# Windowed attention with one matmul per head on 64x32 tiles, keys and values stored without zero blocks, and a new instruction order on every engine

**Profile.** One profiled execution on the slowest core, in us unless ns is written; L12 is line 12 of the kernel. 1 busy time (PEld: TensorE's weight loads), 2 busy tenths in 40 slices (PEclk: granted clock), 3 DMA queues, 4 the chain that ended last, 5 costly groups with the idle time before them and its releaser, 6 DMA issues.

```text
span 458.0 us, 11570 instructions; the slowest of 8 cores (454.4 to 458.0 us)
## 1 busy us (share of the span) xinstructions
PE 401.0 (88%) x4372; PEld 326.0 (71%) x4391; DVE 341.4 (75%) x769; ACT 319.4 (70%) x574; POOL 323.1 (71%) x255
## 2 busy tenths in 40 slices
PE   2967679799989989999999999999999999998774
PEld 2645468587677768777787787877878778786663
DVE  4797794768788757878879788797886888867432
ACT  2661123668697858779787787887878978678642
POOL 6599373786969966696976969769688696567100
PEclk9967575999999989999999999999999999999887
DMA  7952614141534435452465533635336235142200
GB/s 185 264 208 63 219 60 80 44 96 50 136 92 95 119 79 146 180 140 81 107 154 172 139 99 102 185 133 134 114 113 172 93 69 139 48 94 89 52 0 17
DMA packets 24245, 52.22 MB, mean 114 GB/s; under 512 B 2784, under 2 KB 7072, under 8 KB 24192
## 3 DMA queue, kind: packets, MB, share of 16 engines
q1 hardware_dynamic: 24192, 51.50, 40.6%
HBM read 41.07 MB, written 10.42 MB: 112 GB/s over the span
## 4 chain that ended last, share of the span: by engine, by line
PE 73%; ACT 10%; DVE 8%; issue 3%; POOL 2%; DMA 2%; SPq 1%; POOLq 0%; DVEq 0%; ACTq 0%
PE ps L937 16%; PE ps L952 15%; PE ps L1005 9%; PE ps L1050 8%; PE ps L1070 8%; PE ps L1109 6%; ACT pr L682 4%; PE ps L1118 3%; ACT vs L629 2%; PE ps L1078 2%; DMA tr<-in_x 2%; PE ps L994 1%; PE ps L1083 1%; ACT tr L545 1%; ACT kT L670 1%
## 5 line engine op out<-in xcount | busy, mean ns | idle before, releaser
L1431 DVE TENSOR_TENSOR tr<-ps,tabl 128x1024 f32<-128x1024 f32 x76 | 91.3, 1222 | 38.8 <-ACT sq L624 38.8
L428 POOL TENSOR_TENSOR u<-u,rn 128x1024 f32<-128x1024 f32 x38 | 71.6, 1906 | 64.4 <-DVE rn L1198 64.4
L409 POOL TENSOR_TENSOR u<-tr 128x512 f32<-128x512 f32 x76 | 96.1, 1279 | 12.4 <-DVE tr L1431 12.4
L624 ACT ACTIVATE sq<-ps 128x512 f32<-128x512 f32 x76 | 45.4, 599 | 46.8 <-PE ps L937 44.8
L937 PE MATMUL ps<-whi,xs 128*128 128x512 f32 x228 | 73.3, 403 | 0.0
L937 PE MATMUL ps<-wlo,xs 128*128 128x512 f32 x114 | 53.5, 469 | 1.6 <-DVE xs L1403 1.5
L937 PEld LDWEIGHTS ps<-whi,xs 128*128 128x128 f32 x228 | 44.7, 196 | 7.2
L676 ACT ACT_TABLE_LOAD x38 | 48.8, 1283 | 0.7
L421 POOL TENSOR_TENSOR sq<-sq 128x1024 f32<-128x1024 f32 x19 | 45.1, 2372 | 2.6 <-ACT sq L624 2.6
L670 ACT ACTIVATE kT<-ps 64x512 f32<-64x512 f32 x76 | 44.8, 589 | 2.2 <-PE ps L952 0.8
L1005 PE MATMUL ps<-kT,qT 128*32 128x128 f32 x1216 | 42.3, 281 | 2.9 <-ACT kT L647 1.7
(11 more groups left out here) (202 smaller groups left out, 824.7 us busy)
## 6 DMA issues: line engine op xcount, KB each, us to landing
vf<-v_scratch SPq DMA_DIRECT2D x76, 256.0 KB, 5.4
v_scratch<-vs SPq DMA_DIRECT2D x19, 512.0 KB, 2.7
wraw<-in_wqkv SPq DMA_DIRECT2D x18, 512.0 KB, 7.3
wo<-in_wo SPq DMA_DIRECT2D x6, 512.0 KB, 8.7
w<-in_w SPq DMA_DIRECT2D x6, 341.0 KB, 9.3
w<-in_w SPq DMA_DIRECT2D x6, 192.0 KB, 8.6
od<-in_w SPq DMA_DIRECT2D x3, 341.0 KB, 3.7
tr<-in_x SPq DMA_DIRECT2D x3, 256.0 KB, 7.6
```

What stands on the lines that cost most here:

```text
L409: pool.tensor_tensor(uh[:, j, :, :, lo], th[:, j, :, 0, :, lo], th[:, j, :, 1, :, hi], ALU.add).then_inc(added, 1)
L428: pool.tensor_tensor(x, x, rn[:, g % 2, j * H:(j + 1) * H].unsqueeze(2).broadcast_to([P, H, DH]), ALU.mult).then_inc((q_normed, k_normed)[ ...
L624: act.activation(sq[:, c * 512:c * 512 + 512], ps[:, QK_BANK[c], :], ACT.Square).then_inc(squared, 1)
L1431: v.tensor_tensor(tr[:, c, :, :].rearrange("p s (h d) -> p s h d", d=DH), q, cs, ALU.mult).then_inc(rotated, 1)
```

**Starting point.**

| what | before |
|---|---|
| time, median of 3 runs | 462.01 us (460.38 to 500.7) |
| the profiled execution: time, span of its slowest core | 460.53 us, 458.0 us |
| TensorE matmuls busy | 401.0 us (88% of the span), 4372 matmuls |
| VectorE, ScalarE, GpSimd busy | 341.4, 319.4, 323.1 us |
| chain that ended last | 73% TensorE, 10% ScalarE, 8% VectorE |
| score matmuls (L1005) | 1216 records, 42.3 us busy, mean 281 ns |
| value matmuls (L1050) | 1216 records, 41.9 us busy, mean 279 ns |
| copies of the keys (L670) | 76 of 64x512, 44.8 us busy, mean 589 ns |
| ScalarE's longest wait class: `square` (L624) for projections (L937) | 44.8 us |
| VectorE: `rotate` (L1431) for `square` (L624) | 38.8 us |

**Computes.**

```python
# 16 heads of 64, window w = 32; look() gives each window of keys or values the window before it, too
bk2, bv2 = (look(bk), look(bv))
sim = einsum('bhwie,bhwje->bhwij', bq, bk2) * 8.0        # 32 queries x 64 keys per head and window
sim = where(mask, -finfo.max, sim)
attn = softmax(sim, -1)
out = einsum('bhwij,bhwje->bhwie', attn, bv2)            # contraction over the 64 keys
```

**Change tried.**

- `scores` and `values` make one matmul per head and window: 64 contracted rows (the head's own half of the partitions), 32 result rows and 64 columns. The two heads of a pair write to different PSUM banks. That is 64 matmuls per tile for scores and 64 for values, in place of 32 and 32.
- `kT` and `vf` lose the axis of zero blocks. The copy of the keys out of PSUM takes two instructions of 128x512 per tile in place of four of 64x512, and `carry_k` moves half as many elements. The zeroing at the start shrinks.
- A bank now holds the even or the odd heads. So the two `row_max` and the two `output` of a tile each wait for both calls of `scores` and `values`. The host lays out the weights of the values and of the output projection to match.
- The loops of all four compute engines and the place of some calls in them are new. `fold_squares` is on GpSimd before and after.

The core of the diff; in the loops of TensorE and VectorE the lines that are taken away are left out, and the new loops of ScalarE and GpSimd are not shown:

```diff
-        vf = sb("vf", [P, 2, NW, HP * DH])
+        vf = sb("vf", [P, NW, HP * DH])
         qT = sb("qT", [P, HP, P])
-        kT = sb("kT", [P, 2, HP, W + P])
+        kT = sb("kT", [P, HP, W + P])
...
-            pool.memset(kT[:, :, :, :], 0.0).then_inc(cleared, 1)
-            pool.memset(vf[:, 0, :, :], 0.0).then_inc(frames_cleared, 1)
+            pool.memset(kT[:, :, :], 0.0).then_inc(cleared, 1)
+            pool.memset(vf[0:W, 0:2, :], 0.0).then_inc(frames_cleared, 1)
...
-                    act.activation(kT[r, a, :, 0:W].rearrange("p (c j) n -> p c j n", c=2), ps[r, A_BANK, 0:4 * LW].rearrange("p (j c n) -> p c j n", c=2, n=W), ACT.Copy,
-                                   scale=cst[r, C_KS:C_KS + 1]).then_inc(l_k_evac, 1)
+                act.activation(kT[:, :, 0:W].rearrange("p (c j) n -> p c j n", c=2), ps[:, A_BANK, 0:4 * LW].rearrange("p (j c n) -> p c j n", c=2, n=W), ACT.Copy,
+                               scale=cst[:, C_KS:C_KS + 1]).then_inc(l_k_evac, 1)
 
             def carry_k(g):
                 if g == AFTER:
                     return
                 after(act, scored, 2 * g)
-                act.activation(kT[:, :, :, 0:W], kT[:, :, :, P:P + W], ACT.Copy, scale=cst[:, C_KS:C_KS + 1]).then_inc(k_carried, 1)
+                act.activation(kT[:, :, 0:W], kT[:, :, P:P + W], ACT.Copy, scale=cst[:, C_KS:C_KS + 1]).then_inc(k_carried, 1)
 
             def evac_q(g, b):
                 act.wait_ge(q_trans, 2 * g + b + 1)
                 after(act, scored, 2 * g)
                 act.activation(qT[:, 4 * b:4 * b + 4, :], bank(T_BANK[b]), ACT.Copy).then_inc(q_evac, 1)
 
-            def evac_k(g, b, a):
-                if a == 0:
-                    act.wait_ge(k_trans, 2 * g + b + 1)
-                if a == 0 and b == 0:
+            def evac_k(g, b):
+                act.wait_ge(k_trans, 2 * g + b + 1)
+                if b == 0:
                     if g == AFTER:
                         act.wait_ge(scored, 2 * g)
                     else:
                         act.wait_ge(k_carried, g + (g < AFTER))
-                r = slice(DH * a, DH * a + DH)
...
@@ -993,17 +986,18 @@
                 for b in range(2):
                     pe.matmul(ps[:, S_BANK[b], :], identb[:, :], maskb[:, m, :, :].rearrange("p h n -> p (h n)"), start=True, stop=True)
 
-            def scores(g, b):
-
-                pe.wait_ge(k_evac, 4 * g + 2 * b + 2)
-                pe.wait_ge(q_evac, 2 * g + b + 1)
+            def scores(g, n):
+
+                pe.wait_ge(k_evac, 2 * g + n + 1)
+                pe.wait_ge(q_evac, 2 * g + n + 1)
                 if g == AFTER:
-                    pe.wait_ge(l_k_evac, 2)
-                for j in range(4):
-                    hp = 4 * b + j
+                    pe.wait_ge(l_k_evac, 1)
+                for hp in range(4 * n, 4 * n + 4):
                     for w in range(NW):
-                        mm = pe.matmul(ps[W * w:W * w + W, S_BANK[b], j * P:j * P + P], qT[:, hp, W * w:W * w + W],
-                                       kT[:, :, hp, W * w:W * w + 2 * W], start=False, stop=True, skip_group_check=True)
+                        for a in range(2):
+                            r = slice(DH * a, DH * a + DH)
+                            mm = pe.matmul(ps[W * w:W * w + W, S_BANK[a], hp * 2 * W:(hp + 1) * 2 * W], qT[r, hp, W * w:W * w + W],
+                                           kT[r, hp, W * w:W * w + 2 * W], start=False, stop=True, skip_group_check=True)
                 mm.then_inc(scored, 1)
 
             def transpose_p(g, b):
...
...
@@ -1044,11 +1029,12 @@
                         pe.wait_ge(o_normed, 2 * g)
                     else:
                         pe.wait_ge(rotated, 4 * g + 4)
-                for j in range(4):
-                    hp = 4 * b + j
+                for j in range(4 * n, 4 * n + 4):
                     for w in range(NW):
-                        mm = pe.matmul(ps[W * w:W * w + W, O_BANK[b], j * P:j * P + P], pT[:, hp, W * w:W * w + W],
-                                       vf[:, :, w, hp * DH:hp * DH + DH], start=True, stop=True)
+                        for a in range(2):
+                            r = slice(DH * a, DH * a + DH)
+                            mm = pe.matmul(ps[W * w:W * w + W, O_BANK[a], j * DH:(j + 1) * DH], pT[r, j, W * w:W * w + W],
+                                           vf[r, w, j * DH:(j + 1) * DH], start=True, stop=True)
                 mm.then_inc(av_done, 1)
 
             def transpose_o(g, b):
...
@@ -1126,53 +1112,52 @@
 
             pe.wait_ge(masks_ready, 3)
             pe.wait_ge(cleared, 7)
...
+            for g in range(-2, G + 1):
+                if live(g - 1):
+                    ffn_gates(g - 1, 1)
+                if live(g):
+                    transpose_p(g, 0)
+                    transpose_p(g, 1)
+                if live(g - 1):
+                    ffn_gates(g - 1, 0)
+                if live(g):
+                    values(g, 0)
+                    values(g, 1)
+                if live(g - 1):
+                    ffn_out(g - 1)
+                if live(g):
+                    transpose_o(g, 0)
+                if live(g + 1):
+                    mask_scores(g + 1)
                 if live(g):
                     transpose_o(g, 1)
+                    project_o(g, 0)
                 if live(g + 2):
+                    project(g + 2, 0)
                     project(g + 2, 1)
+                if live(g):
+                    project_o(g, 1)
                 if live(g + 1):
                     transpose_q(g + 1, 0)
                     transpose_q(g + 1, 1)
                 if live(g + 2):
                     project(g + 2, 2)
+                if live(g):
+                    ffn_centre(g)
                 if live(g + 1):
                     transpose_k(g + 1, 0)
                     transpose_k(g + 1, 1)
                     scores(g + 1, 0)
                 if live(g):
+                    ffn_variance(g)
                 if live(g + 1):
                     scores(g + 1, 1)
                 if live(g + 2):
                     project(g + 2, 3)
                     project(g + 2, 4)
                     project(g + 2, 5)
                 if live(g):
                     ffn_spread(g)
             for j in range(OUT_TILES):
                 back(j)
...
@@ -1457,7 +1442,7 @@
 
             def row_max(g, b):
                 s = ps[:, S_BANK[b], :].rearrange("p (h n) -> p h n", n=2 * W)
-                v.wait_ge(scored, 2 * g + b + 1)
+                v.wait_ge(scored, 2 * g + 2)
                 v.tensor_reduce(mx[:, 8 * b:8 * b + 8], s, AX, ALU.max).then_inc(max_ready, 1)
 
             def shift_by_max(g):
@@ -1475,12 +1460,12 @@
                 v.reciprocal(ri[:, :], rs[:, :]).then_inc(rsum_ready, 1)
 
             def output(g, b):
-                v.wait_ge(av_done, 2 * g + b + 1)
+                v.wait_ge(av_done, 2 * g + 2)
                 v.wait_ge(rsum_ready, g + 1)
                 after(v, o_trans, 2 * g)
                 v.tensor_tensor(o[:, 512 * b:512 * b + 512].rearrange("p (h n) -> p h n", n=DH),
                                 ps[:, O_BANK[b], :].rearrange("p (h n) -> p h n", n=DH),
-                                ri[:, 8 * b:8 * b + 8].unsqueeze(2).broadcast_to([P, 8, DH]), ALU.mult).then_inc(o_normed, 1)
+                                ri[:, :].rearrange("p (h r) -> p h r", r=2)[:, :, b].unsqueeze(2).broadcast_to([P, 8, DH]), ALU.mult).then_inc(o_normed, 1)
                 if g == AFTER - 2 and b == 1:
                     light_sums()
 
...
+            for g in range(-3, G):
                 if live(g + 1):
                     inv_norms(g + 1, 7)
                 if live(g + 2):
                     rotate(g + 2, 0)
+                if live(g):
+                    add_x(g)
+                if live(g + 2):
                     rotate(g + 2, 1)
                     rotate(g + 2, 2)
                 if live(g):
+                    ffn_variances(g)
                 if live(g + 1):
                     row_max(g + 1, 0)
                     row_max(g + 1, 1)
                     shift_by_max(g + 1)
+                if live(g):
+                    ffn_normalise(g)
                 if live(g + 2):
                     rotate(g + 2, 3)
                 if live(g + 1):
                     row_sums(g + 1)
+                if live(g + 2):
+                    square_sums(g + 2)
+                if live(g):
+                    ffn_gated(g, 0)
+                if live(g + 1):
+                    inv_sums(g + 1)
+                if live(g + 2):
+                    guard_sums(g + 2)
+                if live(g):
+                    ffn_gated(g, 1)
+                if live(g + 2):
+                    inv_norms(g + 2, 0)
+                    inv_norms(g + 2, 1)
+                    inv_norms(g + 2, 2)
+                if live(g):
+                    ffn_gated(g, 2)
+                if live(g + 1):
```

(90 more changed lines are left out.)

67 lines of the change are left out of this document (17 added, 50 removed).

**Predicted.** The prediction took TensorE to bound the loop: 462 us, less 30 for shorter calls of scores and values, plus 11 for waits around the outputs, gives 443 us, with a range of 426 to 464 us.

**Outcome.** Change in run time: +6.2%.

The kernel became slower: 489.9 us (median of 4 runs, 486.3 to 490.3) where the one before took 461.2 us in the same comparison, ratio 1.062 with an interval of 1.055 to 1.069. A second comparison of the same two kernels gave 479.3 against 460.7 us, ratio 1.042 (1.039 to 1.046). The forecast was 443 us. The profiled execution of the first comparison has a span of 487.3 us on its slowest core; its other cores lie between 465.7 and 486.3 us.

A forecast was written before the change was run, and what follows sets the result against it.

The forecast's parts named there:

- shorter calls of scores and values: Scores and values on TensorE: 0.65 us a call in place of 1.04, 1.6 us per tile, 30 us over 19 tiles.
- new waits: TensorE around `output`, which needs both calls of values: 0.6 us per tile lost to waits, 11 us in all.
- pace of instructions: TensorE in scores and values: 5 ns apiece, so 64 matmuls and 64 weight loads need 0.64 us a call.
- ScalarE's two copies: ScalarE loses two copies per tile, which it doesn't need, as it isn't the bound; no saving in the sum.
- The rival that was named: Scores and values: row halves don't overlap or pairs still cost 32 ns; about 520 us; slower by over 2% 0.15.

**Why the prediction was wrong.**

The forecast was 462 us, less 30 for shorter calls of scores and values, plus 11 for new waits. Two steps failed: the 30 us rested on a pace of instructions that doesn't hold over a call, and the time that TensorE stands still for want of instructions was no term of the sum. The second is what made the kernel slower. In a comparison without any stretch at 0.81 of the clock (479.3 against 460.7 us), the slowest core's TensorE was, from 75 us on, busy for 10.4 us less than before (337.8 against 348.2), stood still inside calls for 17.0 us, where it hadn't before, and waited elsewhere for 11.7 us more (41.3 against 29.6).

**The pace of instructions.** The forecast took 5 ns per instruction from the first 55 ns of a call of values, where four matmuls and seven weight loads had begun, and priced a call of 64 matmuls and 64 weight loads at 0.65 us. Over a whole call the pace is slower. After the change a call of scores took 0.79 us at full clock (next matmul at 266.02 us, first at 265.23 us), 6.2 ns per instruction. Scores and values together took 66.4 us of TensorE's time on a core at full clock, where they took 84.2 us: 17.8 us saved, where 30 us had been forecast. The first 55 ns of a call didn't show how fast a long run goes; why the pace falls after them is open. The direction was right: the two row halves do overlap. With the heads' matmuls put one half after the other the calls took 76.8 us where the whole change took 67.3 us, both on the slowest core. On that core 6.5 of the 16.9 us that the calls save are lost again in other matmuls. From 75 us on it spends 39.1 us at half clock where the kernel before spent 21.2, which probably is the reason.

**The supply of instructions: the main cause.** The forecast didn't ask where the instructions come from, and this missing term outweighs the gain. The change takes TensorE from 4372 to 6823 matmuls in the trace, each with a weight load. The instructions arrive in packets of 16 KB, 54 after and 35 before on the slowest core, and the profile counts these on the same 16 transfer engines as the weights. When a packet comes late, TensorE stops in the middle of a call, where the program has no wait; behind bulk loads the stops are longest. Four measurements show it:

- In the profile of the changed kernel at 479.3 us TensorE stopped 61 times on eight cores between two matmuls of the same line (over 0.9 us from start to start, from 75 us on). All 61 stops ended 1.2 to 1.6 us after a packet of instructions had landed. The kernel before has no such stop in its scores and values.
- The kernel before, with each score and value matmul split into two of 64 columns and nothing else changed, took 491.5 us where it took 460.7 us. Stops of 11 to 20 us per core appeared, 6.3 to 14.9 us of them in its scores. Instructions alone cost 30.8 us.
- With the weights of four of the six layers not loaded, this split kernel took 471.6 us beside 459.7 us for the kernel before. The bulk transfers were behind some 19 of the 30.8 us.
- The whole change took 479.3 us (18.6 us over the kernel before), and with the same loads left out 468.5 us (8.8 us over it), so about 10 of the 18.6 us go with the bulk loads. In one call of scores TensorE stopped after 38 matmuls for 3.44 us, behind 2 us in which the transfers ran at 404 GB/s, and without the loads on the same core for 0.70 us after the same 38 matmuls. The waits for other engines were the same with and without the loads. The kernel before with few loads wasn't measured; it has no stops in these calls that the loads could lengthen.

A stop can cost more than its length. With the stop of 3.44 us, which ended at 190.98 us, the granted clock was at half (1.2 GHz instead of 2.4) from 190.6 us on and full again from 194.0 us; at the same stop on two other cores, of 1.80 and 2.07 us, it stayed full. Between 85 and 420 us each core spent 13.7 to 20.5 us at half clock where the kernel before had 0 to 3.4 us. Some of it, at about 92 us, follows a wait of 3.2 us for the first output and comes not from instructions. The Trainium skill, "TensorE: Matmul & The Clock Gate", section "Why this matters for your kernels", warns that idle gaps between bursts of matmuls bring the lower clock back; the trace agrees, with a granted clock of 0.66 on average from 190 to 192 us, where that stop ends.

**Waits of the new order.** The forecast charged 0.6 us per tile for them, on the ground that both outputs now wait for both calls of values. That wait is real. In the old order with the new matmuls the kernel took 507.3 us, with waits of 15.9 us for the outputs and 13.8 us for their copies. The new order hides nearly all of it (2.7 us are left ahead of the transposes), but it brings others that the forecast didn't see: 8.1 us for the normalised feed-forward input, 5.6 us for the copied probabilities, 4.6 us for the keys and 8.4 us for the third gelu, on the core at full clock. It also takes one away: the kernel before waited 15.3 us for the probabilities ahead of their transposes, the changed one 1.6 us. In all, TensorE's waits other than the stops inside calls grew by 10 to 14 us per core. The forecast's 11 us were thus right in size by luck, as they were charged to a wait that the order hides. So a tile without a stop takes 18.9 us where it took 18.8 us, though the calls save 0.9 us of it: waits eat the gain, and the stops make the loss. The gelu's part is the order of ScalarE: with the rounding of weights put behind it the kernel took 477.4 us, about 2 us less than 479.3 us, which was measured in another comparison. The new order around the old matmuls took 483.5 us, of which 15.7 us are waits for four copies of the keys that the whole change doesn't make.

**ScalarE's two copies.** The forecast said that losing them would bring nothing by itself. No run takes them away alone, so this stays open for the old order, in which TensorE waited only 1.1 us for them. In the new order the copies count: TensorE waited 15.7 us for four of them and 4.6 us for two.

**The rival that was named** had a pair of weight load and matmul cost 32 ns as before, or the row halves not overlap, and put the kernel at 520 us. Neither is so: a pair cost 12.3 ns (0.79 us over 64 pairs) and the halves overlap. The loss came by a way that wasn't named.

**The rest of the 489.9 us.** The comparison that gave 489.9 us is 10.6 us above the one that gave 479.3. In all its four executions of the changed kernel, four to six cores were granted a clock that averaged 0.86 to 0.88 over the span, in the profiled one as 147 to 160 us at 0.81 on four cores. In the same comparison the kernel before had none of it in its profile. The changed kernel of the second comparison, and the same with zero queries, with the row halves in turn or with the gelu ahead of the rounding, have no 0.81 in their profiled executions. What brings it on isn't settled. The Trainium skill, "TensorE: Matmul & The Clock Gate", Part 1, tells of a limiter that takes a whole die to 13/16 of the clock once three of its cores run dense matmuls; the level agrees (0.81), but in the profiled execution two cores of each die had it and the other two had not, and the kernel before, with TensorE 87 to 88% busy on each of the eight cores, had none of it. The 0.81 isn't the main cause, as the kernel was 4.2% slower without it.

**What to carry to other kernels.**

Count the instructions of a change, not only the columns: a split that halves the streaming time of small float32 matmuls doubles the instructions that have to be fetched, and in these runs fetches came late behind the weights. Look for "issue" idle time inside one call, where the program has no wait, and lay it beside the packets of instructions and the transfer rate of that stretch: here every such stop ended 1.2 to 1.6 us after a packet landed. A joint wait that a new layout brings has to be scheduled around, and the new order's own waits be counted one by one, before the saving is booked.

**What the runs showed of the hardware.**

- Instructions arrive during the run in packets of 16 KB (0.88 MB in 54), which the profile counts on the same 16 transfer engines as the data. With 13646 matmuls and weight loads a packet is worth some 250 of them, an estimate. Late packets held TensorE in the middle of a call for up to 5.0 us from one matmul's start to the next (the kernel with split matmuls; 4.68 us with the whole change), and it went on 1.2 to 1.6 us after the packet had landed.
- The start of a call before the change, 5 ns per instruction over 55 ns, isn't the pace of a call after it: 6.2 ns per instruction over 128.
- Splitting matmuls of 128 columns on 128x32 tiles into two of 64 lengthened their busy time by 8% with few loads (90.7 against 84.2 us) and by 10% with all of them (92.4 us, some of it at half clock), with no more columns and the gaps not counted.
- With a stop of TensorE of 3.44 us the granted clock fell to half, 0.4 us ahead of the stop's end, and was 0.66 on average in the 2 us around that end (190 to 192 us).
- Stretches of some 150 us at 0.81 of the clock stood on four of eight cores, two of each die, in the profile of one comparison, whose four executions all had four to six cores at 0.86 to 0.88 on average, and on none in the profile of another comparison of the same kernel.
